# Reordering the setup work in the first token steps of an audio-tower kernel

## What was changed

VectorE's table constants and the centring of the class rows (`w_cls`) move from before step 0 to the end of step 1 (`late_set_up`). The bias rows and the input statistics of tile 2 now come straight after the setup. In step 0 the low part of mixing column 2 is taken before the scaling of h, tile 1's low parts before the statistics of h, and mixing columns 0, 1 and 3 last. TensorE transposes the class rows at the end of step 2 instead of step 0, ScalarE copies them in step 2, and the waits move along. The matmul that clears the table bank uses fp16 zeros instead of fp32 zeros, from a buffer that GpSimd clears in addition.

```diff
@@ GpSimd
             pool.memset(small[:, D:2 * D], 0.0)
+            pool.memset(id_lo[1][:, :, :, :], 0.0).then_inc(zeros_made, 1)
             pool.memset(zero_row, 0.0).then_inc(zeros_made, 1)
@@ SyncE
-            sp.wait_ge(zeros_made, 1)
+            sp.wait_ge(zeros_made, 2)
@@ ScalarE, step
                 if isinstance(s.i, int) and s.off == 0:
                     copy_xT(s + 1)
-                    act_e.wait_ge(w_clsT_done, 1)
-                    act_e.copy(w_clsT[:, :, :], p_logits[:, 0:KD * NE2].rearrange("p (k n) -> p k n", k=KD)).then_inc(w_clsT_copied, 1)
                     norm_x(s + 2)
                     return
...
                 copy_T(s + -2, xf_transposed, p_xfT, xfT, logits_done, xfT_copied)
+                if isinstance(s.i, int) and s.off == 2:
+                    act_e.wait_ge(w_clsT_done, 1)
+                    act_e.copy(w_clsT[:, :, :], p_logits[:, 0:KD * NE2].rearrange("p (k n) -> p k n", k=KD)).then_inc(w_clsT_copied, 1)
                 norm_o(s + -2)
@@ VectorE
                 if route:
                     slots.hot_high()
+                if isinstance(s.i, int) and s.off == 1:
+                    late_set_up()
...
+            def late_set_up():
+
+                links.chain(dve.tensor_scalar(same_i[:, :], same_i[:, :], HI.bit_length() - 1, None, ALU.arith_shift_right))
...
+                links.chain(dve.tensor_scalar(same_half[:, :, :], half_at[:, :, :], part_half_f[:, :], None, ALU.is_equal))
+
+                dve.wait_ge(w_cls_loaded, 16)
+                links.chain(dve.tensor_reduce(w_cls_mean[:, :], w_cls_sb, AX.X, ALU.add))
+                links.chain(dve.tensor_scalar(w_cls_mean[:, :], w_cls_mean[:, :], 1.0 / D, None, ALU.mult))
+                dve.tensor_scalar(w_cls_sb, w_cls_sb, w_cls_mean[:, :], None, ALU.subtract).then_inc(w_cls_centred, 1)
+
             def first_step(s):
 
                 norm_h = NormH(s)
                 norm_h.stats()
                 norm_h.aggregate()
                 norm_h.centre()
-                stats_x(s + 2)
-                aggr_x(s + 2)
+                lower_m(2)
                 norm_h.scale()
+                low_x(s + 1, 0)
+                low_x(s + 1, 1)
                 norm_h.stats_of_h()
                 norm_h.aggregate_h()
-                low_x(s + 1, 0)
-                low_x(s + 1, 1)
+                for m in (0, 1, 3):
+                    lower_m(m)
...
             for k in range(4, KX):
                 lower_w(k)
-            links.chain(dve.tensor_scalar(same_i[:, :], same_i[:, :], HI.bit_length() - 1, None, ALU.arith_shift_right))
...
-            dve.tensor_scalar(w_cls_sb, w_cls_sb, w_cls_mean[:, :], None, ALU.subtract).then_inc(w_cls_centred, 1)
             dve.wait_ge(rows_loaded, 16 * 5)
             dve.wait_ge(b1_done, 1)
             links.chain(dve.tensor_tensor(b_all, p_logits[:, :], b_all, ALU.add))
             links.chain(dve.tensor_copy(b_rows[:, :], b_all))
             dve.tensor_tensor(b_rows[P // 2:P, :], b_all[P // 2:P, :], b_rows[P // 2:P, :], ALU.subtract).then_inc(b_ready, 1)
-            for m in range(KD):
-                lower_m(m)
+            stats_x(Step(0, 2, 2))
+            aggr_x(Step(0, 2, 2))
             tile_steps(dve, step)
@@ TensorE, mix
-                if isinstance(t.i, int) and t.off == 0:
-                    pe.wait_ge(m_lo_ready, KD)
@@ TensorE, transpose_w_cls: from after step 0 to the end of step 2
                 last.then_inc(w_clsT_done, 1)
-                pe.wait_ge(m_lo_ready, KD)
-                pe.wait_ge(zeros_made, 1)
-                pe.matmul(p_table[:, :], zero_row[:, 0:P], zero_row[:, 0:GROUPS * P], start=True, stop=False, skip_group_check=True)
+                pe.wait_ge(zeros_made, 2)
+                zeros = id_lo[1][:, :, :, :].rearrange("p g l e -> p (g l e)")
+                pe.matmul(p_table[:, :], zeros[:, 0:P], zeros[:, 0:GROUPS * P], start=True, stop=False, skip_group_check=True)
@@ TensorE, step
                 embed(s, 0, KX)
+                if isinstance(s.i, int) and s.off == 3:
+                    pe.wait_ge(w_clsT_copied, 1)
...
                 if isinstance(s.i, int) and s.off == 1:
-                    pe.wait_ge(w_clsT_copied, 1)
+                    pe.wait_ge(m_lo_ready, KD)
                 transpose_d(s + -1, xn_ready, xn, p_xnT, (xnT_copied, xnT_lo_ready), xn_transposed)
...
                 transpose_d(s + -2, h2_ready, h2, p_xfT, (xfT_copied,), xf_transposed)
+                if isinstance(s.i, int) and s.off == 2:
+                    transpose_w_cls()
```

More of the change, by code:

```diff
@@ L337, in draining, with tile_steps @@
             return isinstance(s.i, int) and s.off >= TILES
-        def tile_steps(eng, body, between=None, lag=LAG):
+        def tile_steps(eng, body, lag=LAG):
             looped = (TILES - 1 - PEELED) // 2
@@ L342, in tile_steps @@
                 body(Step(0, s, 2))
-                if s == 0 and between:
-                    between()
             with eng.Fori(0, looped) as i:
@@ L1317, in lower_w_in @@
                 dve.tensor_tensor(w_in_lo[:, k, 0:D - 1], w_in_sb[:, k, 0:D - 1], w_in_hi[:, k, 0:D - 1], ALU.subtract).then_inc(w_in_lo_ready, 1)
+            def late_set_up():
+                links.chain(dve.tensor_scalar(same_i[:, :], same_i[:, :], HI.bit_length() - 1, None, ALU.arith_shift_right))
+                links.chain(dve.tensor_scalar(same_expert[:, :], same_i[:, :], 0.0, None, ALU.is_equal))
+                links.chain(dve.tensor_scalar(part_half[:, :], part_i[:, :], HI8.bit_length() - 1, None, ALU.arith_shift_right))
+                links.chain(dve.scalar_tensor_tensor(part_hi[:, :], part_half[:, :], float(-HI8), part_i[:, :], ALU.mult, ALU.add))
+                links.chain(dve.tensor_copy(part_half_f[:, :], part_half[:, :]))
+                links.chain(dve.tensor_copy(part_hi_f[:, :], part_hi[:, :]))
+                links.chain(dve.tensor_scalar(same_hi[:, :], hi_at[:, :], part_hi_f[:, :], None, ALU.is_equal))
+                links.chain(dve.tensor_scalar(same_half[:, :, :], half_at[:, :, :], part_half_f[:, :], None, ALU.is_equal))
[3 more added lines that the diff above has]
+                dve.tensor_scalar(w_cls_sb, w_cls_sb, w_cls_mean[:, :], None, ALU.subtract).then_inc(w_cls_centred, 1)
             def first_step(s):
@@ L1593, in table, with transpose_w_cls @@
                 last.then_inc(table_done, 1)
+            def transpose_w_cls():
+                pe.wait_ge(w_cls_centred, 1)
+                for k in range(KD):
+                    last = pe.transpose(p_logits[:, k * NE2:(k + 1) * NE2], w_cls_sb[:, k * P:(k + 1) * P], ident[0:NE2, 0:NE2])
+                last.then_inc(w_clsT_done, 1)
+                pe.wait_ge(zeros_made, 2)
+                zeros = id_lo[1][:, :, :, :].rearrange("p g l e -> p (g l e)")
+                pe.matmul(p_table[:, :], zeros[:, 0:P], zeros[:, 0:GROUPS * P], start=True, stop=False, skip_group_check=True)
             def step(s):
                 embed(s, 0, KX)
+                if isinstance(s.i, int) and s.off == 3:
+                    pe.wait_ge(w_clsT_copied, 1)
                 if has(s + -4) and not final(s + -3):
@@ L1675, in _ @@
             last.then_inc(m_done, 1)
-            tile_steps(pe, step, transpose_w_cls)
+            tile_steps(pe, step)
             last_u = (TILES - 1) % 2
```

## What the kernel has to compute

```python
h = layer_norm(layer_norm(x.reshape(64, 23, 1024), g1, b1) @ W + b, g2, b2)          # 1024 -> 512

xi  = layernorm(h) @ W_in.T                                    # 2 x 512 channels
nr, ni = B_real * xi, B_imag * xi                              # state rs = is = 0 (times cos, sin)
y   = sum(C_real * nr - C_imag * ni, axis=-1)
h   = h + (layernorm(h) + rmsnorm(y @ W_out.T) * norm_w)

xf  = layernorm(h)
scores = softmax(xf @ w_cls.T)                                 # 64 classes
top8   = top_k(scores + bias, 8)
w      = scores[top8] / sum(scores[top8]) * 1.5
for each routed expert e: acc += w_e * ((silu(xf @ Wg_e) * (xf @ Wu_e)) @ w_down_e)
h   = h + acc * (1 + sum of the weights of the zero-experts)
```

## Where the time went without the edit

| | |
|---|---|
| time, median of 3 runs | 453.04 us (452.82 to 453.46) |
| profiled execution | 456.75 us, span 454.9 us |
| PE busy | 376.7 us (83%) |
| DVE busy | 366.1 us (80%) |
| ACT busy | 278.8 us (61%) |
| POOL busy | 186.0 us (41%) |

### Profiler output for the unedited kernel

The page is one execution under the profiler, slowest core; times in us unless marked ns, Lnnn a source line. Parts: engine busy times, 40 slices in busy tenths (PEclk is TensorE's granted clock), DMA queues, the critical chain, the costliest instruction groups (busy, mean ns, idle before and its releaser), DMA issues.

```text
span 454.9 us, 7913 instructions
## 1 busy us (share of the span) xinstructions
PE 376.7 (83%) x1838; PEld 294.8 (65%) x1838; DVE 366.1 (80%) x790; ACT 278.8 (61%) x452; POOL 186.0 (41%) x305
## 2 busy tenths in 40 slices
PE   4899799999999999572599999999999999798100
PEld 4686478887777877451477777777777777576000
DVE  3899777999999988787689999998999999786032
ACT  4544245755565555355389988888888897786000
POOL 5312125345444533415645545545654456122200
PEclk9999889999999999975599999999999999899655
DMA  8993767267222011111199999999999999963498
GB/s 279 334 216 103 263 200 217 78 210 221 94 96 71 34 38 49 48 52 45 52 307 307 366 370 334 362 352 334 349 355 381 348 335 356 374 189 49 89 422 333
DMA packets 50009, 102.48 MB, mean 225 GB/s; under 512 B 6731, under 2 KB 7371, under 8 KB 49968
## 3 DMA queue, kind: packets, MB, share of 16 engines
q1 hardware_dynamic: 42496, 90.68, 56.7%
q0 software_dynamic: 6752, 11.15, 11.8%
q10 hardware_dynamic: 720, 0.21, 0.2%
HBM read 88.40 MB, written 19.32 MB: 237 GB/s over the span
## 4 chain that ended last, share of the span: by engine, by line
PE 26%; DVE 22%; issue 15%; DMA 8%; ACT 5%; POOL 3%; SPq 2%; DVEq 1%; POOLq 0%; ACTq 0%
PE bank L1716 14%; PE bank L1740 7%; DMA ring<-in_L_ffn_w_gate_up_dram 3%; DMA ring<-odd_sums 3%; ACT w_hi L887 3%; PE bank L1700 2%; PE bank L1725 2%; DVE w_lo L1433 2%; DVE h L1018 1%; DVE w_lo L1428 1%; DVE hc L1012 1%; DVE xn L1422 1%; POOL rs_a L563 1%; DVE attn L1040 1%; PE bank L1556 1%
## 5 line engine op out<-in xcount | busy, mean ns | idle before, releaser
L1428 DVE TENSOR_TENSOR w_lo<-ring,w_hi 128x1024 fp32r<-128x1024 f32 x38 | 46.3, 1218 | 4.5 <-DMA small<-token_rows,slot_row 2.9
L1433 DVE TENSOR_TENSOR w_lo<-ring,w_hi 128x1024 fp32r<-128x1024 f32 x37 | 45.0, 1216 | 0.0
L1428 DVE TENSOR_TENSOR m_all<-ring,m_all 128x1024 fp32r<-128x1024 f32 x36 | 43.8, 1216 | 0.8 <-ACT m_all L881 0.8
L1716 PE MATMUL bank<-m_all,late 128*128 128x512 f32 x144 | 41.1, 406 | 0.4 <-issue 0.4
L881 ACT CAST w_hi<-ring 128x1024 fp32r<-128x1024 f32 x38 | 38.1, 1056 | 2.1 <-DMA ring<-in_L_ffn_w_gate_up_dram 2.1
L887 ACT CAST w_hi<-ring 128x1024 fp32r<-128x1024 f32 x37 | 38.5, 1040 | 0.0
L881 ACT CAST m_all<-ring 128x1024 fp32r<-128x1024 f32 x36 | 36.1, 1056 | 1.7 <-DMA ring<-in_L_ffn_w_gate_up_dram 1.5
L630 POOL DMA_INDIRECT small<-token_rows,slot_row x24 | 30.4, 1269 | 10.7 <-issue 10.7
L1556 PE MATMUL bank<-m_all,late 128*128 128x512 f32 x96 | 27.1, 427 | 3.8 <-ACT late L725 3.8
L1716 PEld LDWEIGHTS bank<-m_all,late 128*128 128x128 f32 x144 | 25.7, 188 | 6.3 <-issue 0.8
L1443 DVE TENSOR_TENSOR xnT_lo<-bank,late 128x256 fp32r<-128x256 f32 x37 | 15.7, 424 | 16.5 <-ACT late L899 16.2
(11 more groups left out here) (267 smaller groups left out, 1044.8 us busy)
## 6 DMA issues: line engine op xcount, KB each, us to landing
ring<-in_L_ffn_w_gate_up_dram SPq DMA_DIRECT2D x37, 1024.0 KB, 10.0
ring<-in_L_ffn_w_down_dram SPq DMA_DIRECT2D x37, 512.0 KB, 11.4
xt<-in_x_dram SPq DMA_DIRECT2D x53, 64.0 KB
sums<-h SPq DMA_DIRECT2D x12, 256.0 KB, 2.2
odd_sums<-h SPq DMA_DIRECT2D x12, 256.0 KB, 3.3
token_rows<-xf SPq DMA_DIRECT2D x11, 272.0 KB, 2.2
ring<-sums SPq DMA_DIRECT2D x4, 736.0 KB, 8.4
ring<-odd_sums SPq DMA_DIRECT2D x4, 736.0 KB, 9.6
```

The costliest lines, as they stand in the source:

```text
L1428: dve.tensor_tensor(wgu_lo[u][:, half, :], wgu[w][:, half, :], wgu_hi[u][:, half, :], ALU.subtract).then_inc(wgu_lo_ready, 1)
L1433: dve.tensor_tensor(wdn_lo[u], wdn[w], wdn_hi[u], ALU.subtract).then_inc(wdn_lo_ready, 1)
L1716: last = pe.matmul(p_gu[u][:, :], (xeT_lo if part == 1 else xeT)[u][:, k, :], (wgu_lo if part == 2 else wgu_hi)[u][:, k, :], start=(part = ...
```

## On the chip

The edit saved 1.0% of the run time.

| | before | with the change |
|---|---|---|
| time, median of 4 runs | 453.25 us (452.82 to 454.59) | 448.61 us (447.65 to 450.48) |
| ratio, 95% interval | | 0.9898 (0.9858 to 0.9937) |
| granted TensorE clock over the span | 0.925 | 0.939 |

The kernel became 4.64 us faster. The two profiled spans, 454.9 and 445.6 us, differ by more: the execution profiled before took 456.75 us, 3.5 us above its median, and the one profiled after took 447.65 us, the fastest of its four, so the difference of the spans is not the effect.

What follows compares the result with a forecast made beforehand. The prediction saw no single engine saturated in the first token steps, where TensorE and VectorE wait on each other. It summed 6.8 - 3.0 + 1.0 - 0.4, about 4.4 to 4.6 us gained, for 448.4 us, range 446.6 to 450.3.

Steps and rivals of the forecast that it cites:

- 2.30 us: TensorE's wait for the second tile's low parts, one step after the first tile; predicted to be removed, gaining 2.30 us.
- the 1.98 us that the bias matmul waits: First tile: its product is complete 1.98 us before the bias matmul, which waits for bias rows; all claimed as gain.
- The charge for the moved work: End of the second step: the 2.99 us of table constants and class rows returns, charged wholly to VectorE.
- a wait of 0.97 us: Wait for the rms factor, predicted to be hidden behind the moved block of table constants and class rows; 0.97 us.
- 2.48 us: Low parts of the mixing matrix between the bias and the first tile's statistics, mostly taken out; 2.48 us gained.
- The three terms: Gains of 1.98, 2.48 and 2.30 us, predicted to start the second tile's statistics about 6.8 us earlier.
- The charge of 0.4 us for the class transposes: Class transposes and zeros matmul on TensorE ahead of the fourth step, whose class maximum already waits 0.70 us; 0.4 us charged.
- The clock as the rival: An experiment's rival: the gain comes from TensorE keeping full clock; feeding the kernel before saves 3 us or more; no chance given.

## Looking back

### Why the prediction was right or wrong

**The outcome.** The forecast was 448.4 us; measured were 448.61 us against 453.25 us before (ratio 0.9898, 0.9858 to 0.9937). The main cause is that VectorE waits less between the setup and the fourth token step: for the same 63 instructions it was idle for 9.43 us before and for 4.58 us after. The largest wait taken out is 2.5 us of h (the embedding's output) for a factor from GpSimd. Before, tile 2's input statistics stood between tile 0's centring and scaling, and GpSimd, which works in program order, took tile 2's factor first, at 52.57 us, although tile 0's variance had been there since 50.01 us. With only these statistics put back in step 0 the kernel took 453.91 us (ratio 1.0005, 0.9983 to 1.0027), and the wait for GpSimd was there again with 1.95 us.

**The place of the statistics: the step that the prediction missed.** It gave their move no price. It booked 2.30 us instead as TensorE's wait for tile 1's low parts and put its removal down to their earlier place in VectorE's order. With that order put back alone TensorE did not wait at that pass, and the kernel took 450.48 us (0.9926, 0.9885 to 0.9968). With the statistics put back TensorE waited 1.88 us there, though the low parts kept their new place. So the 2.30 us was a consequence of VectorE standing still for GpSimd. The times of the kernel before agree: its low parts ended at 57.90 us, without the wait of 2.51 us they would have ended at about 55.4 us (an estimate), and TensorE's pass ahead of the wait ended at 55.65 us.

**The bias rows.** The prediction took the 1.98 us that the bias matmul waits as time to be won. With the table constants and class rows put back ahead of the bias rows the kernel took 452.18 us (0.998, 0.9959 to 1.0000). With the same order and 15 useless matmuls in TensorE's two waits of 2.1 us it took 449.79 us (0.9912, 0.9883 to 0.9942), though the bias matmul came as late after the setup (4.91 us, without them 4.90). Without them the two passes behind the waits took 3.75 and 2.95 us at a granted clock of 0.53 (50 to 56 us), near its lower level of 1.2 GHz; with them 2.09 and 2.03 us at 1.00. Counted from the end of the setup, the old order costs 2.91 us at VectorE's scaling of tile 2's mixing output (`attn`) without the useless matmuls and 0.70 us with them. So most of what the wait cost was paid through TensorE's clock. The Trainium skill, "TensorE: Matmul & The Clock Gate", section "HAM oscillation — how this bites in real kernels", tells of this pattern: work shorter than the wait behind it, so that the next piece starts at the half clock. The traces here agree in the pattern, with 1.4 us of work between the two waits of 2.1 us and then 3.75 us for eight matmuls in place of 2.13; the waits in that example are longer than these.

**The charge for the moved work.** The prediction charged the 2.99 us of table constants and class rows in full in the second step, less a wait of 0.97 us that they would hide, so 2.0 us. The block took 2.91 us there, but from the second tile's statistics to `attn` of tile 0 VectorE needed only 0.66 us more (9.78 instead of 9.12 us): its idle time in that stretch fell from 2.66 to 0.94 us, as it also lost waits of 0.45 and 0.71 us for ScalarE behind TensorE's slow transposes. The charge was about three times what it cost.

**The low parts of the mixing matrix.** The prediction booked 2.48 us for moving them off the path. Put back ahead of step 0, alone, they brought 454.10 us (1.0006, 0.9981 to 1.0031), more than twice the term: the token bank came free 1.64 us later, the passes behind TensorE's wait of 3.43 us took 3.19 and 2.52 for 2.13 and 2.03 us, and the clock fell once more in the third step (0.72 from 68 to 74 us).

**The sum.** The three terms made 6.8 us. The second tile's statistics started 7.37 us earlier, of which 0.59 us was there when VectorE left the setup, so 6.78 us: the sum met, though one of its terms had a wrong cause and another counted mostly through the clock. The charge of 0.4 us for the class transposes was about 0.6 us (the shift falls from 6.71 at `attn` of tile 0 to 6.13 at that of tile 1). Counted from the setup, 5.4 us arrive in the fifth step, where the forecast's terms leave 4.4; the medians show 4.64 us, and the profiled execution after was the fastest of its kernel. That the forecast met the median to 0.2 us is in good part luck: the clock was left out, and the charge was too high.

**The clock as the rival.** With TensorE fed in the old order the clock stayed at 1.00 and the kernel took 452.31 us (0.9973, 0.9953 to 0.9994): about 1.2 us of the gain comes from the clock alone, the larger part from VectorE's waits. The parts of the change do not add up: three of them (the place of tile 2's statistics, of the mixing parts and of the setup work), each put back alone, take most or all of the gain. Each of the three brings back a wait of TensorE of 1.9 to 3.4 us with slow matmuls behind it; that the clock and not the wait carries the loss was tried for the setup work only.

**What stays open.** In the third step TensorE waits 2.2 us for ScalarE in the changed kernel, and the clock stayed at 1.00 in its one profile. In the runs with the statistics, the low parts of tile 1 or the mixing parts put back it waited 2.2 to 2.6 us there and the clock fell to 0.72 to 0.82, which cost about 1.5 us at VectorE's first maximum over the class logits (it waited 2.7 to 3.0 instead of 1.4 us). What decides this was not tried. The four executions of the changed kernel differ by their clock (0.939, 0.937, 0.932 and 0.929 over the span, from the fastest to the slowest), so it may fall there in the slower ones, too; no trace of them shows where. Nor was any part of the change put alone into the kernel before, or the fp16 zeros and the later class transposes run by themselves. The zeros can have held little in the kernel before: the next pass began at 50.95 us, 0.15 us after its token bank was free.

### What to carry to other kernels

When a helper engine serves several chains in program order, look at what it serves first: an operation moved on the main engine can hold the helper for another chain. Count the main engine's idle time over a stretch with the same instructions before and after, rather than adding waits of several engines, which share causes. A wait of TensorE of about 2 us can cost nearly as much again in slow matmuls behind it (1.88 us were followed by eight matmuls that took 1.4 us longer), and need not; a run with useless matmuls in the wait tells its length from its clock. Before two traces are compared at a late moment, look at a moment ahead of the change: here it already differed by 0.59 us.

### What the runs showed of the hardware

With the setup work put back ahead of the bias rows, TensorE's waits of 2.08 and 2.07 us, with 1.4 us of matmuls and transposes between them, were followed by 16 matmuls at 3.75 and 2.95 us per eight. The same waits filled by matmuls, up to gaps of 0.59 and 0.46 us, left the clock at 1.00. A single wait can be enough, and the same length need not be: in the third step of the changed kernel a wait of 2.21 us was followed by no slow matmul (2.13 us for eight), in the same place with the statistics of tile 2 put back another of 2.21 us by eight that took 3.68 us.

GpSimd kept to its program order. In the kernel before it stood idle up to 52.57 us for one tile's statistics, while another tile's had been ready since 50.01 us.
